# Attention heads on 64-row halves of the TensorE array, and the first attention's keys placed by TensorE

## The chip, the cores and the metric

The kernel runs on the 8 NeuronCores of one Trainium2 chip as one program. Two cores share one of four sequences: both compute everything up to the last layer for the whole sequence of 256 rows, and in the last layer each finishes its own 128 rows. Nothing passes between cores. The metric is the device time in microseconds of the slowest core. Each core has five engines with queues of their own: TensorE (PE; PEld is its weight load), VectorE (DVE), ScalarE (ACT), GpSimd (POOL) and SyncE (SP, which issues most DMAs).

## The reference

Four layers, each a cross attention and a feed-forward part, both added to the stream x after a layer normalisation:

```python
x = x + _L0_xattn_ref(_layernorm(x), ctx_1024, mask, Wq, Wk, Wv, Wo)   # 16 heads of 8, 512 keys
x = x + _L0_ffn_ref(_layernorm(x), ...)        # 8 experts, hidden 512, gelu, top 2
x = x + _L1_xattn_ref(ctx_1024, _layernorm(x), ...)   # allowed = key // 4 <= query
x = x + _L1_ffn_ref(_layernorm(x), ...)        # 8 experts, hidden 352, gated, top 2
x = x + _L2_xattn_ref(_layernorm(x), ctx_1024, key mask, attention mask, ...)
x = x + _L2_ffn_ref(_layernorm(x), ...)        # 8 experts, hidden 256, gated
x = x + _L3_xattn_ref(_layernorm(x), ctx_1024, ctx_1024, ...)
x = x + _L3_ffn_ref(_layernorm(x), ...)        # convolution, self attention, 8 experts, hidden 512
```

Each cross attention is, for 256 queries, 512 keys, model width 128 and 16 heads of width 8:

```python
scores = jnp.einsum('bhqd,bhkd->bhqk', q, k) / jnp.sqrt(jnp.float32(D_HEAD))
scores = jnp.where(mem_mask, scores, -jnp.inf)
attn = jax.nn.softmax(scores, axis=-1)
out = jnp.einsum('bhqk,bhkd->bhqd', attn, v)
```

## The kernel before, in words

**Tiling and blocks.** Rows are worked in tiles of 128: two tiles of queries (t = 0, 1), four of keys. The program is a chain of blocks with a barrier of all engines between them: `first_attention` (the attention a = 0: keys, queries, all of tile 0 and the first half of tile 1's scores), then `experts(l)` for l = 0, 1, 2. Each of these holds the experts of layer l for both tiles, what is left of attention l for tile 1, the keys of the next attention (`prep` = l + 1), all of its tile 0 and a part of its tile 1. Then come `self_attention` (a = 4, 256 keys, 128 own rows) and `experts(3)`.

**How a head is multiplied.** Keys and queries are cut into three bf16 parts each (high, middle, low), and six products of parts make one product of fp32 quality. A head has 8 features, so its contraction has 6 x 8 = 48 rows. Heads go in pairs: `QOP[:, p, :]` holds both queries of pair p, head m at rows 48m to 48m + 47, then one row of ones (row 96) and four rows for the negated row maximum (high and low part for each head). `KOPS[:, a % 2, p, m, :]` is a key operand for each head: its own 48 rows filled, the other head's rows zero, the row 96 with the key mask, two shift rows of -1. So every score product contracts all 128 rows. The zeros are set once in the first block (`cleared`).

**The parts of an attention.** `turn`, `kept`, `project`, `high`, `cut` turn a tile of x, project it and cut it into parts. `place` (L564) gathers the parts into the operand by matmuls with the 0/1 table `PLACE_Q`; `placed` copies them out. `scores` (L581) multiplies queries by keys, one matmul of 512 columns a head, `maxima` (L783; L780 where a mask is added) takes the row maximum on DVE, alternating between two banks. For every four heads `parts` (L437, L439) cuts the maxima into two bf16 parts on POOL, `shift` (L599) transposes them on PE, and `shifted` (L719) copies the rows into QOP on ACT. `scores_t` (L626) makes the transposed scores of a pair with the maximum already subtracted, eight matmuls of 128 columns; `exps` (L733) takes the exponential of 1024 columns on ACT; `sums` (L649) multiplies by the values in column tiles of 32, four heads side by side; `rows`, `divide`, `cols`, `out` finish. In the third attention (a = 2) a mask is first put into the bank by two matmuls of 512 columns (L622), in the causal tile (a = 1, t = 0) small staircase matmuls (L630) follow each product. Transposes of shift and rows, the output columns and rows share PSUM bank 7, in a fixed order (`turns`).

**How keys get to their rows.** The three parts (`k_hi`, `k_mid`, `k_lo` in `KPARTS`) are stored to DRAM (L370) and read back into their rows of KOPS by six transfers (`keys_place`, L380), all from SyncE's queue. In the first block two more transfers write the -1 rows and one the mask row, and the expert weights (L890) come behind the six in the same queue. The self-attention places its keys by TensorE (L1634, copies L1583) instead.

**What sets the order.** In the expert blocks and the first block a planner (`Steps`) gets each step's predecessors and a cost from tables (`PE_US` and others) and writes a fixed order for each engine. In the first block the keys, their cuts and the normalisation stand outside the planner in an order written by hand.

## Time and profile before

| what | us |
|---|---|
| median of three runs | 372.14 (371.83 to 384.49) |
| profiled execution, span of its slowest core (core 5) | 386.6 |
| the same execution, core 2 | 368.4 |
| TensorE busy on core 2 | 300.2 |
| VectorE busy on core 2 | 215.1 |
| ScalarE busy on core 2 | 188.4 |

The profiled execution's own time is known as the span of its slowest core. The cores do the same work with other data. Six of them had a lower granted TensorE clock in this execution; cores 2 and 3 (368.4 and 368.9 us) are near the median of the runs, so rows are read from core 2. Busy times of TensorE count each matmul until its last result is written, though the next one starts earlier. The distance between the starts of two matmuls tells what one costs.

### The profile page before, as it was taken

To read this page: it belongs to the slowest core of one execution; us is meant where nothing else is said; L and a number is where in the kernel's file an instruction comes from. 1 tells how busy PE (TensorE), PEld (TensorE's weight loads), DVE (VectorE), ACT (ScalarE), POOL (GpSimd) and SP (SyncE) were. 2 spreads that over 40 slices of the span, in tenths; PEclk is the share of its full clock that TensorE was granted. 3 is DMA by queue.
4 is the path that set the end of the run, shared out by engine and by line. 5 is a ranking of instruction groups with operands and counts; after the bars stand their busy time and mean duration, and the time that the engine had idled before them with its cause. 6 is when DMAs were issued, how large, how long until landed. Compare 5 with 4: busy or idle time off the path is not lost. (4 is left out here: it accounts for less than half of the span.)

```text
span 386.6 us, 8778 instructions; the slowest of 8 cores (368.4 to 386.6 us)
## 1 busy us (share of the span) xinstructions
PE 322.4 (83%) x3278; PEld 248.5 (64%) x3278; DVE 215.7 (56%) x677; ACT 189.3 (49%) x400; POOL 72.4 (19%) x160
## 2 busy tenths in 40 slices
PE   3616857999799989999899997999799987598695
PEld 2512536977398847978599663876478745385494
DVE  8605755364963576473876346671599492243322
ACT  2221635788167616368134633447336746167263
POOL 9600006010270105000110101501040010001200
PEclk9999985999878888888888888888899999889999
DMA  3169700110048201100035200120027300000000
GB/s 90 54 162 341 216 13 28 64 35 2 3 108 261 98 2 42 66 18 3 2 104 147 80 2 0 55 68 4 2 78 239 122 2 2 2 0 2 3 0 8
DMA packets 12084, 24.41 MB, mean 63 GB/s; under 512 B 1817, under 2 KB 7434, under 8 KB 11914
## 3 DMA queue, kind: packets, MB, share of 16 engines
q1 hardware_dynamic: 12042, 23.85, 20.2%
q8 instruction: 27, 0.44, 0.5%
q14 instruction: 15, 0.12, 0.1%
HBM read 22.10 MB, written 1.64 MB: 61 GB/s over the span
## 5 line engine op out<-in xcount | busy, mean ns | idle before, releaser
L733 ACT ACTIVATE PT<-PS 128x1024 f32<-128x1024 f32 (+1 forms) x64 | 61.6, 983 | 20.8 <-PE PS L626 17.5
L1441 PE MATMUL PS<-W,H 128*128 128x128 f32 (+1 forms) x352 | 70.4, 301 | 0.1
L581 PE MATMUL PS<-KOPS,QOP 128*128 128x512 bf16 x128 | 51.0, 427 | 19.4 <-issue 9.3
L1427 PE MATMUL PS<-XNT,W 128*128 128x128 f32 (+1 forms) x384 | 64.5, 303 | 1.5 <-DVE H L1328 0.8
L783 DVE TENSOR_REDUCE NM<-PS 128x1 f32<-128x512 f32 x80 | 51.8, 683 | 21.2 <-PE PS L581 20.7
L1441 PEld LDWEIGHTS PS<-W,H 128*128 128x128 f32 (+1 forms) x352 | 58.4, 215 | 1.7 <-DVE X L1313 0.3
L1427 PEld LDWEIGHTS PS<-XNT,W 128*128 128x128 f32 (+1 forms) x384 | 56.4, 210 | 4.1 <-ACT XNT L1355 1.9
L626 PE MATMUL PS<-QOP,KOPS 128*128 128x128 bf16 (+3 forms) x512 | 43.9, 226 | 2.2 <-ACT QOP L719 1.0
L626 PEld LDWEIGHTS PS<-QOP,KOPS 128*128 128x128 bf16 x512 | 36.0, 103 | 14.0 <-issue 8.3
L1364 ACT ACTIVATE H<-PS,C 128x128 f32<-128x128 f32 x96 | 35.1, 367 | 18.0 <-PE PS L1427 10.9
L1370 ACT ACTIVATE HG<-PS 128x128 f32<-128x128 f32 (+1 forms) x80 | 22.0, 277 | 37.6 <-PE PS L1427 33.4
L649 PE MATMUL PS<-PT,V 128*32 128x128 f32 (+1 forms) x1024 | 36.0, 285 | 1.8 <-ACT OT L715 0.9
L293 POOL TENSOR_TENSOR RSTD<-VE,MINUS_HALF 128x1 f32<-128x1 f32 x20 | 10.9, 552 | 140.2 <-DVE VE L288 139.9
L581 PEld LDWEIGHTS PS<-KOPS,QOP 128*128 128x128 bf16 x128 | 12.3, 102 | 37.6 <-DVE NM L783 14.5
L437 POOL CAST HL<-NM 128x4 bf16<-128x4 f32 x36 | 7.1, 197 | 137.7 <-DVE NM L783 90.9
L649 PEld LDWEIGHTS PS<-PT,V 128*32 128x32 f32 x1024 | 27.7, 115 | 6.2 <-ACT PT L733 2.7
L1328 DVE TENSOR_TENSOR H<-PS,HG 128x128 f32<-128x128 f32 (+1 forms) x80 | 22.1, 285 | 12.2 <-ACT HG L1370 11.7
L1427 PE MATMUL PS<-XE,W 128*128 128x128 f32 x128 | 27.9, 316 | 0.3 <-DVE XE L1223 0.3
L1313 DVE SCALAR_TENSOR_TENSOR X<-PS,GA,X 128x128 f32<-128x128 f32 x48 | 16.8, 349 | 20.4 <-PE PS L1441 19.3
L1427 PEld LDWEIGHTS PS<-XE,W 128*128 128x128 f32 x128 | 22.8, 228 | 2.3 <-DVE XE L1223 1.9
L780 DVE CUSTOM_DVE_ANT_0 SEEN<-PS,NEG 128x512 f32<-128x512 f32 x32 | 21.0, 687 | 2.2 <-PE PS L581 2.2
L564 PE MATMUL PS<-QPARTS,PLACE_Q 128*128 128x128 bf16 x192 | 16.6, 251 | 5.6 <-DVE QPARTS L767 3.1
(208 smaller groups left out, 431.8 us busy)
## 6 DMA issues: line engine op xcount, KB each, us to landing
W<-in_we SPq DMA_DIRECT2D x16, 512.0 KB, 7.8
W<-in_we SPq DMA_DIRECT2D x8, 544.0 KB, 5.0
W<-in_we SPq DMA_DIRECT2D x8, 384.0 KB
k_parts<-KPARTS SPq DMA_DIRECT2D x12, 128.0 KB, 1.8
KOPS<-k_parts SPq DMA_DIRECT2D x8, 192.0 KB
KOPS<-k_parts SPq DMA_DIRECT2D x8, 128.0 KB
WA<-in_wattn SPq DMA_DIRECT2D x1, 1024.0 KB
R<-in_rows SPq DMA_DIRECT2D x1, 648.0 KB
```

What stands on the lines that cost most here:

```text
L581: pe.matmul(bank(2 + i % 2), QOP[:, i // 2, t * P:(t + 1) * P], KOPS[:, a % 2, i // 2, i % 2, :], start=True, stop=True).then_inc(s["score ...
L626: ins = pe.matmul(o[:, x:x + P - q0], KOPS[:, a % 2, p, m, k * P:(k + 1) * P], QOP[:, p, t * P + q0:(t + 1) * P], start=(a != 2), stop=Tru ...
L649: ins = pe.matmul(bank(6)[32 * j:32 * j + 32, q0:P], V[:, a % 2, k, 9 * h:9 * h + 32], PT[:, (NP * t + h // 2) % 8, y:y + P - q0], start=( ...
L733: act.activation(filled(PT[:, u % 8, :]), filled(PS[u % 2 * 2][:, :]), ACT.Exp, scale=SCALE)\
L780: dve.tensor_tensor_reduce(SEEN[:, c % 2, :], x, NEG2[:, t, :] if a == 2 else NEGC[:, :], 1.0, NEG * 4, ALU.add, ALU.max, m).then_inc(s["m ...
L783: dve.tensor_reduce(m, x, AX.X, ALU.max).then_inc(s["maxed"], 1)
L1313: dve.scalar_tensor_tensor(rows_out[:, t, :], bank(4 + r % 2)[:, 0:P], GA[6][:, t, e:e + 1], rows_out[:, t, :], ALU.mult, ALU.add).then_in ...
L1328: dve.tensor_tensor(H[0:z, n % 4, :], bank(UPS[n % 3])[0:z, P:2 * P], HG[0:z, n % 2, :], ALU.mult).then_inc(f["h_made"], 1)
L1364: act.activation(H[:, n % 4, :], bank(UPS[n % 3])[:, 0:P], ACT.Relu if final else ACT.Gelu, bias=col(f"b1_{l}", nch * rounds[r][1] + c)).t ...
L1370: act.activation(HG[0:z, n % 2, :], bank(UPS[n % 3])[0:z, 0:P], ACT.Gelu if l == 1 else ACT.Silu).then_inc(f["acted"], 1)
L1427: ins = pe.matmul(bank(UPS[u % 3])[0:z, i * P:(i + 1) * P], W[:, e, w:w + z], x, start=True, stop=True)
L1441: pe.matmul(bank(4 + r % 2)[:, 0:P], H[0:z, u % 4, :], W[0:z, e, down0 + c * P:down0 + (c + 1) * P], start=(c == 0), stop=(c == nch - 1)). ...
```

## The change

- A head's operand now takes 64 rows: head m of a pair lies on rows 64m to 64m + 63, with a row of ones (row 0 of the half), two shift rows (1, 2) and 48 rows of parts from row 3. `KOPS` has no index for the head any more, and a score product reads 64 rows of both operands (`head_rows`), which makes it a tile of 64 rows of the array.
- `scores_t` alternates between the two heads of a pair. In the causal tile the staircase matmuls come after all products of the pair, in the self-attention likewise tile by tile.
- The shift rows are transposed for each head (four transposes for four heads instead of two). ACT copies the first head's rows, DVE the second's (`shifted_v`, a new step); `scores_t` waits for both.
- In the first block TensorE places the keys: for each pair one matmul of the mask row with `PICK`, three with `PLACE_K`, and a copy by ACT. The transfers through DRAM, the clearing of KOPS and the -1 rows' transfers of that block go. The -1 rows come from `EXTRA`, added in the copy.
- The first block's order is made by the planner too. The weights of the first attention come in four transfers (two from ACT's queue), and six matmuls of 512 columns run before the key product.
- The query copies of the later attentions lose their addend. The self-attention copies two pairs at once and takes one maximum a head.

```diff
-        KOPS = sb("KOPS", [P, 2, NP, 2, SK], BF16)
+        KOPS = sb("KOPS", [P, 2, NP, SK], BF16)
...
+        def head_rows(m, n=USED):
+            return slice(HALF * m, HALF * m + n)
...
-                pe.matmul(bank(2 + i % 2), QOP[:, i // 2, t * P:(t + 1) * P], KOPS[:, a % 2, i // 2, i % 2, :],
+                rows = head_rows(i % 2)
+                pe.matmul(bank(2 + i % 2), QOP[rows, i // 2, t * P:(t + 1) * P], KOPS[rows, a % 2, i // 2, :],
                           start=True, stop=True).then_inc(s["scored"], 1)
...
                 for j in range(GROUP // 2):
-                    ins = pe.transpose(bank(7).bitcast(BF16)[ONE_ROW:ONE_ROW + SHIFT_ROWS, j * P:(j + 1) * P],
-                                       HL[:, t, GROUP // 2 * g + j, :], IDB[:, :], tile_position=(0, ONE_ROW))
+                    for m in range(2):
+                        ins = pe.transpose(bank(7).bitcast(BF16)[head_rows(m, SPECIAL), j * P:(j + 1) * P],
+                                           HL[:, t, GROUP // 2 * g + j, m, :], IDB[:, :], tile_position=(0, HALF * m))
...
                 pe.wait_ge(s["x_read"], turn["shift", t, p // 2] + 1)
+                pe.wait_ge(s["shifted"], NG * t + p // 2 + 1)
...
+                for k, (x, q0) in enumerate(places):
+                    for m, o in enumerate(heads):
+                        rows = head_rows(m)
+                        ins = pe.matmul(o[:, x:x + P - q0], KOPS[rows, a % 2, p, k * P:(k + 1) * P],
+                                        QOP[rows, p, t * P + q0:(t + 1) * P], start=(a != 2 and k == 0), stop=True,
...
-                     query_bank(a, t).rearrange("p (j n) -> p j n", j=NP // 2), IDF[:, ONE_ROW:ONE_ROW + 1])\
+                     query_bank(a, t).rearrange("p (j n) -> p j n", j=NP // 2), None if a else EXTRA[:, 0:1])\
...
+            def shift(t, g):
+
+                dve.wait_ge(s["x_made"], turn["shift", t, g] + 1)
+                rows = head_rows(1, SPECIAL)
+                dve.tensor_copy(QOP[rows, GROUP // 2 * g:GROUP // 2 * (g + 1), t * P:(t + 1) * P],
+                                bank(7).bitcast(BF16)[rows, 0:GROUP // 2 * P]
...
-                    dve.memset(KOPS[:, 0, 0:NP // 2, :, :].rearrange("c p m n -> c (p m n)").bitcast(F32), 0.0)\
-                       .then_inc(s["cleared"], 1)
...
-                    keys_place(sp, s, a, SK)
...
+                        act.activation(KOPS[:, a % 2, p, :], bank(K_BANKS[p % len(K_BANKS)]), ACT.Identity,
+                                       bias=EXTRA[:, 1:2]).then_inc(s["k_copied"], 1)
...
+                    pe.wait_ge(s["consts"], 1)
+                    for _ in range(6):
+                        ins = pe.matmul(bank(1), IDB[:, :], SPECIALS[:, :], start=True, stop=True)
...
+                        pe.matmul(o, PICK[:, :], MROW[:, :], start=True, stop=False, skip_group_check=True)
+                        for part in range(3):
+                            ins = pe.matmul(o, PLACE_K[:, p, part, :], KPARTS[:, part, :], start=False, stop=(part == 2),
+                                            skip_group_check=True)
```

**Where the order moves.** First, TensorE at the start of the first block, before: L310 and L314 make keys and values, L545 turns x, L549 projects, L564 places queries, L581 is the score product.

```order
1 L310 MATMUL PS<-CTX,WA 128x512
2 L314 MATMUL PS<-WA,CTX 128x128 x4
3 L545 MATMUL PS<-IDF,XN 128x128 x2
4 L549 MATMUL PS<-XNT,WA 128x128 x2
5 L564 MATMUL PS<-QPARTS,PLACE_Q 128x128 x48
6 L581 MATMUL PS<-KOPS,QOP 128x512 x6
```

The same place after the change, from the first key step to the first scores: L1096 and L1098 are a key step, L591 places queries, L609 is the score product.

```order
11 L1098 MATMUL PS<-KPARTS,PLACE_K 128x512 x3
12 L591 MATMUL PS<-QPARTS,PLACE_Q 128x128 x12
13 L1096 MATMUL PS<-MROW,PICK 128x512
14 L1098 MATMUL PS<-KPARTS,PLACE_K 128x512 x3
15 L1096 MATMUL PS<-MROW,PICK 128x512
16 L1098 MATMUL PS<-KPARTS,PLACE_K 128x512 x3
17 L591 MATMUL PS<-QPARTS,PLACE_Q 128x128 x12
18 L1096 MATMUL PS<-MROW,PICK 128x512
19 L1098 MATMUL PS<-KPARTS,PLACE_K 128x512 x3
20 L1096 MATMUL PS<-MROW,PICK 128x512
21 L1098 MATMUL PS<-KPARTS,PLACE_K 128x512 x3
22 L609 MATMUL PS<-KOPS,QOP 128x512 x2
```

Six of the eight key steps and two of the four query placings now stand ahead of the first scores, and the other two of each among the scores.

Second, TensorE in the third attention's tile 0, inside the second expert block, before: L622 puts the mask into a bank, L626 multiplies one head (four key tiles), L599 transposes shifts, L545 turns the next rows.

```order
512 L622 MATMUL PS<-NEG2T,IDB 128x512
513 L626 MATMUL PS<-QOP,KOPS 128x128 x4
514 L622 MATMUL PS<-NEG2T,IDB 128x512
515 L626 MATMUL PS<-QOP,KOPS 128x128 x4
516 L599 MATMUL PS<-IDB,HL 5x128 x2
517 L545 MATMUL PS<-IDF,XN 128x128
```

The same place after the change (L652 mask, L658 both heads of a pair, L628 shifts, L568 the next rows).

```order
443 L652 MATMUL PS<-NEG2T,IDB 128x512 x2
444 L658 MATMUL PS<-QOP,KOPS 128x128 x8
445 L652 MATMUL PS<-NEG2T,IDB 128x512 x2
446 L658 MATMUL PS<-QOP,KOPS 128x128 x8
447 L628 MATMUL PS<-IDB,HL 3x128 x4
448 L568 MATMUL PS<-IDF,XN 128x128
```

The masks of both heads now come first and the eight products, in turns between the heads, behind them; the shift transposes are four.

Third, TensorE among the experts of tile 1 in the second expert block, after the change (before it stands alike, with L581, L1427 and L1441): L1529 and L1543 are the experts' two products.

```order
402 L1543 MATMUL PS<-W,H 128x128
403 L609 MATMUL PS<-KOPS,QOP 128x512
404 L1529 MATMUL PS<-XNT,W 128x128 x2
405 L1529 MATMUL PS<-XNT,W 96x128 x2
406 L1543 MATMUL PS<-W,H 128x128 x2
407 L1529 MATMUL PS<-XNT,W 128x128 x2
408 L1543 MATMUL PS<-W,H 128x128
409 L609 MATMUL PS<-KOPS,QOP 128x512
```

A score product stands alone between matmuls of full rows, as before, but it is now one of 64 rows.

## Rows read from the trace of the kernel before

**Rows 1.** The list of cores: span, then mean granted TensorE clock.

```profile
core 2: 368.4 us, clock 0.934
core 5: 386.6 us, clock 0.881
```

**Rows 2.** Windows of core 2 by block; the first line names the columns.

```profile
core 2: us, PE busy (x) PEld busy (x) DVE busy (x) ACT busy (x) POOL busy (x), PEclk, DMA share, GB/s
0.00:31.60 31.60, 10.90 (x65) 8.15 (x66) 14.54 (x27) 7.05 (x13) 15.06 (x36) 0.86 0.39 111
31.60:59.40 27.80, 20.01 (x227) 11.00 (x229) 18.98 (x41) 10.74 (x17) 2.68 (x10) 0.81 0.59 178
59.40:141.80 82.40, 74.45 (x846) 60.05 (x850) 50.62 (x160) 51.11 (x114) 19.82 (x34) 0.91 0.22 70
141.80:223.40 81.60, 74.90 (x822) 59.60 (x828) 55.06 (x193) 42.79 (x95) 12.61 (x28) 0.99 0.19 55
223.40:314.60 91.20, 78.92 (x940) 59.73 (x947) 58.19 (x203) 49.58 (x97) 17.08 (x37) 0.98 0.19 61
```

**Rows 3.** Timeline of core 2, first block: start us, us it took, instruction, idle before.

```profile
3.26 0.29 POOL L920 CAST IDB<-IDF 128x128 bf16<-128x128 f32 x1
...
4.83 2.05 PE L310 MATMUL PS<-CTX,WA 128*128 128x512 f32 x2 [4.83 <-DMA WA<-in_wattn]
...
11.62 0.69 DVE L338 TENSOR_TENSOR KPARTS<-KREST,KPARTS 128x512 bf16<-128x512 f32 x1 [0.52 <-ACT KPARTS L354]
...
12.88 9.82 SPq L380 DMA_DIRECT2D KOPS<-k_parts  x6
...
16.29 3.54 PE L564 MATMUL PS<-QPARTS,PLACE_Q 128*128 128x128 bf16 x32 [3.05 <-DVE QPARTS L767]
...
21.19 0.84 PE L564 MATMUL PS<-QPARTS,PLACE_Q 128*128 128x128 bf16 x12 [1.36 <-ACT QOP L715]
...
31.34 0.63 PE L581 MATMUL PS<-KOPS,QOP 128*128 128x512 bf16 x1 [9.30 <-issue]
31.58 4.08 DVE L783 TENSOR_REDUCE NM<-PS 128x1 f32<-128x512 f32 x6 [14.17 <-remote]
...
59.42 1.28 ACT L1380 ACT_TABLE_LOAD   x1 [4.68 <-PEq L866]
```

**Rows 4.** Timeline of TensorE on core 2 in the first expert block.

```profile
85.75 0.61 PE L626 MATMUL PS<-QOP,KOPS 128*128 128x128 bf16 x8
...
128.35 0.18 PE L630 MATMUL PS<-STAIR,IDB 128*128 128x32 bf16 x1
128.46 0.28 PE L599 MATMUL PS<-IDB,HL 128*5 128x128 bf16 x2
128.66 0.23 PE L626 MATMUL PS<-QOP,KOPS 128*128 128x128 bf16 x1
...
129.16 0.18 PE L630 MATMUL PS<-STAIR,IDB 128*128 128x32 bf16 x1
129.27 0.76 PE L649 MATMUL PS<-PT,V 128*32 128x128 f32 x32
```

**Rows 5.** Windows of core 2 in the expert blocks, columns as in rows 2.

```profile
86.00:92.00 6.00, 5.99 (x141) 5.01 (x138) 2.57 (x9) 5.87 (x10) 0.51 (x3) 1.00 0.01 3
...
190.00:200.00 10.00, 9.89 (x84) 9.31 (x85) 7.33 (x27) 4.55 (x14) 0.40 (x2) 1.00 0.63 187
205.00:215.00 10.00, 9.86 (x183) 7.46 (x184) 3.47 (x10) 5.96 (x8) 0.00 (x0) 1.00 0.01 3
```

**Rows 6.** Groups by line, core 2: count, busy us, mean ns, idle before.

```profile
L733 ACT ACTIVATE PT<-PS 128x1024 f32<-128x1024 f32 (+1 forms) x64 | 61.1, 984 | 16.7 <-PE PS L626 13.8 <-PE PS L630 2.1
L783 DVE TENSOR_REDUCE NM<-PS 128x1 f32<-128x512 f32 x80 | 51.8, 683 | 20.5 <-remote 16.8 <-PE PS L581 3.2
...
L719 ACT ACTIVATE QOP<-PS 5x256 bf16<-5x256 bf16 x32 | 12.1, 377 | 15.7 <-PE PS L599 15.0
...
L813 DVE TENSOR_SCALAR QOP<-PS,IDF 128x512 bf16<-128x512 f32 x12 | 9.0, 751 | 11.7 <-PE PS L564 11.7
...
L1541 DVE TENSOR_REDUCE NM<-PS 128x2 f32<-128x512 f32 x8 | 5.4, 690 | 4.2 <-PE PS L1648 4.2
```

More of the change, by code:

```diff
@@ L517, in turns, with shifts_to @@
                     turn[a][tuple(step)] = len(turn[a])
+        def shifts_to(turn, step):
+            return sum(x[0] == "shift" and turn[x] < turn[step] for x in turn)
         def key_tiles(a, t):
@@ new lines, in rest @@
+                    def rest():
+                        dve.wait_ge(s["c"], 16)
+                        keys_rest_vector(dve, s, a, SK, bank(4))
+                    own = {"n_stats": stats, "n_scale": lambda t: norm_scale(dve, first, X, XN, t, t + 1),
+                           "k_rest_v": rest, "k_low_v": lambda: keys_low_vector(dve, s, SK)}
+                    do = attention_vector(dve, a, s, None, chain, turn[a])
+                    for whose, what, *where in order["dve"]:
+                        if whose == "f":
+                            own[what](*where)
+                        else:
+                            do(what, *where)
@@ L992, in _ @@
+                    own = {"k_high": high, "k_mid": lambda: keys_middle(act, s, SK), "k_copied": copied, "v_kept": values}
+                    do = attention_scalar(act, a, s, turn[a])
+                    for whose, what, *where in order["act"]:
+                        if whose == "f":
+                            own[what](*where)
+                        else:
+                            do(what, *where)
                 @block.tensor
                 def _(pe):
-                    pe.wait_ge(s["ctx"], 16)
@@ L1004, in first_attention @@
+                    own = {"keys": keys, "values": values, "k_set": k_set}
+                    do = attention_tensor(pe, a, s, s, None, turn[a])
+                    for whose, what, *where in order["pe"]:
+                        if whose == "f":
+                            own[what](*where)
+                        else:
+                            do(what, *where)
             return s, turn[a]
@@ L1488, in put_row @@
                 return time
-            for p in range(NP):
-                put_row(OWN_LAGS["pair"] * p, p, "place", "placed")
-                shifted = put_row(OWN_LAGS["pair"] * p, p, "scores", "maxima")
-                if p % 2:
-                    u = p // 2
-                    end = put_row(shifted, u, "parts", "shift", "shifted", "scores_t", "exps", "sums", "summed", "rows",
-                                  "divide")
+            for u in range(NG):
+                put_row(2 * OWN_LAGS["pair"] * u, u, "place", "placed")
+                for p in (2 * u, 2 * u + 1):
+                    shifted = put_row(OWN_LAGS["pair"] * p, p, "scores", "maxima")
+                end = put_row(shifted, u, "parts", "shift", "shifted", "scores_t", "exps", "sums", "summed", "rows",
+                              "divide")
             put_row(end, 0, "cols", "c_kept", "out")
```

377 lines of the change are left out of this document (220 added, 157 removed).

## The prediction

> **What bounds the kernel now.** I read the list of cores first. The slowest core of the profiled execution, core 5, took 386.6 us at a granted clock of 0.881, while core 2 took 368.4 us at 0.934 [rows 1]. The median of three runs is 372.14 us, so core 2 is the ordinary case, and about 3.7 us (372.1 less 368.4) lie outside its span. Every sum below is made on core 2, and its result is taken off 372.1.
>
> The busy times by block come next [rows 2]. In the first 31.6 us TensorE works 10.9 us. In the three expert blocks it is busy 74.5 of 82.4, 74.9 of 81.6 and 78.9 of 91.2 us, so these 255 us are TensorE's. The timeline of the start says why the first stretch is so empty [rows 3]. The last part of the keys is cut at 11.62 + 0.69 = 12.3 us. Then the queue of SyncE issues six transfers that place it, in 9.82 us from 12.88, and the first score product runs at 31.34, when they have landed. VectorE makes its first maximum at 31.58. Between 12.3 and 31.3 us the only work for the result is the placing of queries; everything that needs keys waits for memory. The next block's first table load stands at 59.42, so the first block is 59.4 us long.
>
> **The first block: the keys placed by TensorE.** The six transfers are replaced by 8 steps of one mask matmul and three placing matmuls of 512 columns, each step copied out by ScalarE. Before the first step the same chain stands as today: keys, high part, rest, middle, low. It loses one thing and gains one. Six warming matmuls of 512 columns now run before the key product. At this point the array runs at 1.2 GHz: 32 placing matmuls of 128 columns took 3.54 us, about 107 ns each, and twelve at 21.19 took 0.84, which is (0.84 - 0.22)/11 = 56 ns each, the pace of 2.4 GHz [rows 3]. At 107 ns for 128 columns six times 512 columns are 2.6 us. The identity in bf16 is ready at 3.26 + 0.29 = 3.5 us [rows 3], and after the change about then too, so they end at 6.0, and the key product begins 1.2 us later than its 4.83. In exchange VectorE no longer clears half of KOPS ahead, and one tile is normalised before the keys' rest is cut instead of two. I take k_lo at 11.4 us, 0.9 earlier than now.
>
> From there TensorE's written order counts: six key steps and two query placings stand ahead of the first scores. At 2.4 GHz (56 ns for 128 columns, so 0.22 us for 512) a step is 4 x 0.22 = 0.88 us and a query placing 12 x 0.056 = 0.67, together 6.6 us. ScalarE beside it copies 4 key pairs and 2 query halves first, each near the 0.69 us of a 512-column operation, with a handover each, so 5 to 6 us. That gives scores at 18.0. At 1.2 GHz throughout, the 6.6 us double, and scores begin at 24.6. Since TensorE is busy from 3.5 us on nearly without a hole, I take the fast level for most of it and the first maximum at 19.0: **12.6 us earlier** than 31.58 (bounds 7.0 and 13.6).
>
> What follows is 27.8 us long today, at a mean clock of 0.81 [rows 2], with 24 maxima of 683 ns (16.4 us) as its backbone [rows 6]. VectorE there gets a second copy of every shift row. No row shows that operation; the nearest are ScalarE's own copy of such a piece, 377 ns [rows 6], and nothing. I take 0.3 us, four times on the way, +1.2. The last four key copies and the second tile's query placings now lie inside this stretch, beside the first maxima. The gain is that the array is already at 2.4 GHz when it starts, where today the long wait leaves it at the low level; I put it at 2.0 us (between 0 and 4). Together -0.8, and **the first block gives -13.4 us** (bounds -16 and -7). The expert weights are now requested right behind the inputs instead of behind the six transfers (12.88 + 9.82 = 22.7 us), so the earlier end of the block doesn't wait for them.
>
> **Score products as two row tiles.** Today a head's product uses all 128 rows, of which half hold zeros. After the change it uses 64 rows, and two heads can lie in the array together. I weigh three pieces.
>
> Transposed scores: a pair's eight matmuls take 0.61 us for x8 with the last one's tail of 0.22, so (0.61 - 0.22)/7 = 56 ns each [rows 4]. If the two heads overlap, four steps of 56 replace eight: 0.22 us less for each pair of heads. That tiles side by side do overlap here is shown by the sums, where 32 matmuls in column tiles pass in 0.76 us, 17 ns apart for up to 128 columns [rows 4]. The bounds are 0 and 0.22; I take 0.21.
>
> Changes of the tiling: this is the price. In the rows of the second attention [rows 4] the last 32-column matmul of full rows begins at 128.35 and the column-tiled transpose at 128.46; such a matmul is followed by the next of its kind 0.025 to 0.03 us later, so the change costs 0.08. Two transposes of 56 ns begin at 128.46 and the next full matmul at 128.66: 0.20 less 0.11, again 0.09. At 129.16 and 129.27 the same 0.11 stands before the sums. A change thus costs 0.09 us each way. The order of TensorE's instructions holds 30, 32 and 40 changes between full and column-tiled work in the three expert blocks before. Counting 64-row products as a third kind, there are 71, 86 and 96: 151 more, since a lone score product between expert matmuls is entered and left. No row shows a change to 64-row tiles; the bounds are 0 and, if every change also bares a weight load, about 0.2. I take 0.09, the row of column tiles.
>
> The Trainium skill has a rule that speaks against this change: "TensorEngine Tiling (Array Packing)", section Key Properties, says that changing the tiling mode, not just the tile, drains the engine. For column tiles this trace agrees, with the 0.09 us above; for rows no run here shows it yet. By that rule the changes are paid as summed below, without it they are free.
>
> What of this lies on the path is read from stretches [rows 5]. From 86 to 92 us both TensorE (5.99 of 6.00) and ScalarE (5.87) are full: exponentials of 984 ns a pair bound it, so faster products give nothing there and the additional changes fit into what they save. From 190 to 200 us, the experts of the second block's second tile, TensorE has 9.89 of 10.00 and VectorE 7.33: there every change is paid. From 205 to 215 (9.86 against ScalarE's 5.96) the masked pairs are TensorE's too. There each pair now goes from mask to heads and back, two changes for 0.18 against 0.21 saved, so nearly nothing is left. Going through the order with these three patterns, I count 91 of the additional changes in stretches that TensorE fills: 22 in the first expert block, 32 in the second, 37 in the third. 91 x 0.09 = **+8.2 us**. Pairs in such stretches: 16 of the third attention and 8 of the fourth at 0.21, and 8 of the causal tile at 0.10 (its pieces are short), **-5.8 us**.
>
> Waits and copies: a pair's transposed scores now wait for two engines' shift copies. VectorE's stands behind a maximum of up to 0.68 us [rows 6] in its queue, and bank 7, the column and row transposes of the same attention, are held by it. In the stretches where scores of the next tile are still made this bares some 0.2 us, about 8 times: +1.5 (0 to 5). VectorE's query copies lose their addend; 751 ns [rows 6] becomes perhaps 700, twelve times, -0.6 (0 to -1).
>
> **The self-attention.** Its key placing has the same matmuls, in four copies instead of eight. Eight maxima of 690 ns over two heads become sixteen over one. If half the time of one is its length and a tenth of a microsecond is fixed, that is 16 x 0.40 instead of 8 x 0.69, 0.9 more, with 6 more changes (0.5), partly beside one another: **+0.9** (-1 to +3).
>
> **The sum**: -13.4 + 8.2 - 5.8 + 1.5 - 0.6 + 0.9 = -9.2; 372.1 - 9.2 = 362.9, called 363.0.
>
> **The rivals.** (1) The forecast, 363: chance 0.50. (2) Going to 64-row tiles costs nothing, because only column tiles make the array empty: the 8.2 us fall away, 354.8. For it: no row shows the change. Against it: column tiles pay both ways. 0.17. (3) The two heads run one after another, since each matmul brings its own weights of 128 columns: the 5.8 us are not saved, 368.8. Against it: a matmul of 32 columns with 128 columns of weights passes in 25 to 30 ns [rows 4], so two loads fit into 56. 0.15. (4) The array stays at 1.2 GHz while it places the keys: scores begin at 24.6, 5.6 us later than taken, 368.6. 0.13. (5) **Slower than before**: a change to row tiles costs 0.25 us, because the array is emptied and the next weights can only then be loaded. Place: the lone score products between expert matmuls. 91 x 0.16 more = 14.6, which makes 377.6. It decides from a price of 0.09 + 9.2/91 = 0.19 us. 0.05; against it stands the 0.09 of every such row here.
>
> **How the numbers follow.** About 2% (7.4 us) is what a measurement can tell from no change, so faster means under 364.7. Case 1 spreads by some 4 us either way through the start and the waits, and two thirds of it lie below: 0.33. Case 2 all, 0.17. Cases 3 and 4 seldom, 0.05. That is 0.55 faster, 0.42 the same, 0.03 slower. A tenth is left out below 353 (case 2 with a quicker start) and a tenth above 372 (case 5, or 3 and 4 together).
>
> **What would show it.** The first score product at 18 to 19 us; copies of keys by ScalarE at 0.69; the first barrier at 46 instead of 59.4. Eight transposed score matmuls in some 0.25 us instead of 0.45. A gap of 0.11 us at each change from expert to score product. The three expert blocks together about 3 us longer than 255.2. It is wrong if the first block ends after 50 us, or if the expert blocks shrink: then row tiles are free, or TensorE did not bound them.

## The result and the profile after

| | before | after |
|---|---|---|
| time, us | 372.2 (371.83 to 384.49, 4 runs) | 380.61 (378.77 to 381.88, 4 runs) |
| ratio of after to before, 95% interval | | 1.0211 (1.0168 to 1.0254) |
| median span of a core, us | 368.4 | 375.4 |
| first block, us (core 2; core 3 after) | 59.4 | 49.0 |
| three expert blocks together, us | 255.2 | 269.9 |

The change makes the kernel 2.1% slower (1.7 to 2.5%), where 363.0 was forecast. In many executions some cores have a lower granted clock whatever the kernel, so experiments are compared by their **span**, the median over all cores within 2% of the kernel's shortest one (before: 368.3 to 368.7 throughout), while the ratios are of whole times, and those of e10, e11 and e13 come from executions in which most cores of both kernels had the lower clock. The time of the slowest core lies 3.5 to 5 us over the span. The expectations below are given in times, those of e14 and e15 in spans.

The list of cores after, which answers to [rows 1]:

```profile
core 2: 376.8 us, clock 0.872
core 3: 372.9 us, clock 0.879
```

Windows of core 3 by block, as [rows 2]: the start up to the first score product, the rest of the first block, three expert blocks.

```profile
core 3: us, PE busy (x) PEld busy (x) DVE busy (x) ACT busy (x) POOL busy (x), PEclk, DMA share, GB/s
0.00:18.20 18.20, 13.73 (x70) 6.57 (x70) 8.20 (x27) 8.65 (x15) 9.12 (x33) 1.00 0.82 240
18.20:49.00 30.80, 23.93 (x272) 12.92 (x271) 19.95 (x45) 14.23 (x23) 2.67 (x10) 0.75 0.32 94
49.00:134.70 85.70, 77.68 (x866) 58.39 (x866) 53.11 (x168) 50.20 (x114) 19.25 (x33) 0.88 0.21 68
134.70:223.30 88.60, 82.61 (x844) 59.66 (x844) 58.22 (x201) 42.49 (x95) 12.58 (x28) 0.90 0.17 50
223.30:318.90 95.60, 84.03 (x971) 56.56 (x971) 62.31 (x215) 48.17 (x97) 16.99 (x37) 0.89 0.17 58
```

The clock column reads 1.00 for the whole start. The stretch behind it is 30.8 us long where 27.8 stood, at 0.75: about half of it at 1.2 GHz. The expert blocks grew by 3.3, 7.0 and 4.4 us, at 0.88 to 0.90 where [rows 2] has 0.91, 0.99 and 0.98. Transfers (a DMA share of 0.21, 0.17 and 0.17 in the expert blocks, where [rows 2] has 0.22, 0.19 and 0.19) are no part of it.

Timeline of core 3 in the first block, as [rows 3]:

```profile
3.45 2.74 PE L1073 MATMUL PS<-SPECIALS,IDB 128*128 128x512 bf16 x6 [3.45 <-POOL IDB L969]
5.98 1.24 PE L312 MATMUL PS<-CTX,WA 128*128 128x512 f32 x2
...
9.58 0.69 DVE L340 TENSOR_TENSOR KPARTS<-KREST,KPARTS 128x512 bf16<-128x512 f32 x1 [0.44 <-ACT KPARTS L356]
...
10.45 0.38 PE L1096 MATMUL PS<-MROW,PICK 1*128 1x512 bf16 x1
10.76 0.82 PE L1098 MATMUL PS<-KPARTS,PLACE_K 128*128 128x512 bf16 x3
...
11.68 0.69 ACT L1055 ACTIVATE KOPS<-PS,EXTRA 128x512 bf16<-128x512 f32 x1 [0.76 <-PE PS L1098]
...
18.21 0.39 PE L609 MATMUL PS<-KOPS,QOP 51*128 51x512 bf16 x2
18.63 1.29 DVE L820 TENSOR_REDUCE NM<-PS 128x1 f32<-128x512 f32 x2 [6.66 <-PE PS L609]
...
49.05 1.28 ACT L1482 ACT_TABLE_LOAD   x1 [4.99 <-PEq L930]
```

First scores at 18.21, first maximum at 18.63, a key copy 0.69: as forecast. On the way two misses cancel, and that was luck. The last part of the keys is cut at 9.58 + 0.69 = 10.3 us, 1.1 earlier than taken: the key product takes 1.24 us behind the six warming matmuls, where it took 2.05 in [rows 3]. (The six themselves take 2.74 us, the pace of 1.2 GHz, although the clock column reads 1.00 there.) And the six key steps and two query placings take 18.21 - 10.45 = 7.8 us instead of 6.6. The mask matmul on one row is a tile of its own: it begins at 10.45 and the placing one at 10.76, 0.31 later instead of 0.22, and it is left and entered eight times.

Timeline of TensorE on core 3 in the first expert block, which answers to [rows 4]:

```profile
67.71 0.39 PE L1529 MATMUL PS<-XE,W 128*128 128x128 f32 x2
68.03 0.39 PE L609 MATMUL PS<-KOPS,QOP 51*128 51x512 bf16 x1
68.34 0.49 PE L1543 MATMUL PS<-W,H 128*128 128x128 f32 x2
...
79.79 0.62 PE L658 MATMUL PS<-QOP,KOPS 51*128 51x128 bf16 x16
```

A lone score product holds the array from 68.03 to 68.34, 0.31 us for a matmul of 0.22: leaving costs 0.09. The same three steps on core 2 of e1 (an experiment below), where the lone product has 128 rows:

```profile
66.69 0.39 PE L1550 MATMUL PS<-XE,W 128*128 128x128 f32 x2
66.92 0.38 PE L617 MATMUL PS<-KOPS,QOP 128*128 128x512 bf16 x1
67.13 0.39 PE L1564 MATMUL PS<-W,H 128*128 128x128 f32 x2
```

Their distances are 0.23 and 0.21 us, against 0.32 and 0.31 on 51 rows: entering costs 0.09 too.

Sixteen transposed products of two pairs pass in 0.62 with a tail of 0.22, (0.62 - 0.22)/15 = 27 ns each against 56 in [rows 4]: two heads do lie in the array together.

Groups by line, core 2, as [rows 6]:

```profile
L820 DVE TENSOR_REDUCE NM<-PS 128x1 f32<-128x512 f32 x80 | 52.3, 685 | 17.7 <-PE PS L609 17.4
L658 PE MATMUL PS<-QOP,KOPS 51*128 51x128 bf16 (+3 forms) x512 | 27.8, 237 | 1.0 <-DVE QOP L826 0.6 <-DVE X L1415 0.4
...
L826 DVE COPY QOP<-PS 3x256 bf16<-3x256 bf16 x32 | 9.3, 289 | 9.4 <-PE PS L628 8.5
L858 DVE CAST QOP<-PS 128x512 bf16<-128x512 f32 x12 | 8.3, 692 | 11.3 <-PE PS L591 11.3
...
L1648 DVE TENSOR_REDUCE NM<-PS 128x1 f32<-128x256 f32 x16 | 6.1, 420 | 4.6 <-PE PS L1769 4.4
```

Every duration that the sum took is there: 289 ns for VectorE's shift copy (0.3 taken), 692 for a query copy (700), 420 for a maximum over one head (400). So no operation takes much longer than was thought. The loss must sit in what these pieces do to the rest.

### The profile page after: what moved, and what is told of

It reads as the page before. It is cut to its first block and busy times, and to the rows that moved or that the text cites. A ratio compares the mean times of both kernels' runs of the same rounds, so it can differ in the third digit from the quotient of the medians.

```text
span 376.8 us, 9023 instructions; the slowest of 8 cores (372.9 to 377.0 us)
## 1 busy us (share of the span) xinstructions
PE 326.8 (87%) x3364; PEld 226.8 (60%) x3364; DVE 221.2 (59%) x722; ACT 188.6 (50%) x404; POOL 66.0 (18%) x156
## 5 line engine op out<-in xcount | busy, mean ns | idle before, releaser
L1543 PE MATMUL PS<-W,H 128*128 128x128 f32 (+1 forms) x352 | 66.5, 287 | 0.2
L1529 PE MATMUL PS<-XNT,W 128*128 128x128 f32 (+1 forms) x384 | 61.3, 290 | 0.5 <-ACT XNT L1457 0.4
L609 PE MATMUL PS<-KOPS,QOP 51*128 51x512 bf16 x128 | 47.2, 426 | 11.0 <-DVE NM L820 5.4
L1543 PEld LDWEIGHTS PS<-W,H 128*128 128x128 f32 (+1 forms) x352 | 52.3, 197 | 4.4 <-issue 2.0
L1529 PEld LDWEIGHTS PS<-XNT,W 128*128 128x128 f32 (+1 forms) x384 | 52.2, 198 | 4.5 <-ACT XNT L1457 1.7
L683 PE MATMUL PS<-PT,V 128*32 128x128 f32 (+1 forms) x1024 | 39.4, 301 | 3.4 <-ACT OT L751 2.2
L683 PEld LDWEIGHTS PS<-PT,V 128*32 128x32 f32 x1024 | 30.0, 122 | 8.7 <-issue 4.0
L609 PEld LDWEIGHTS PS<-KOPS,QOP 51*128 51x128 bf16 x128 | 10.7, 95 | 33.3 <-DVE NM L820 15.8
L658 PE MATMUL PS<-QOP,KOPS 51*128 51x128 bf16 (+3 forms) x512 | 27.8, 237 | 1.0 <-DVE QOP L826 0.6
L658 PEld LDWEIGHTS PS<-QOP,KOPS 51*128 51x128 bf16 x512 | 18.3, 103 | 14.4 <-issue 10.8
L1529 PE MATMUL PS<-XE,W 128*128 128x128 f32 x128 | 26.7, 304 | 0.0
L1529 PEld LDWEIGHTS PS<-XE,W 128*128 128x128 f32 x128 | 21.0, 213 | 2.4 <-DVE XE L1325 1.5
```

The source lines that it names most:

```text
L609: pe.matmul(bank(2 + i % 2), QOP[rows, i // 2, t * P:(t + 1) * P], KOPS[rows, a % 2, i // 2, :], start=True, stop=True).then_inc(s["scored ...
L658: ins = pe.matmul(o[:, x:x + P - q0], KOPS[rows, a % 2, p, k * P:(k + 1) * P], QOP[rows, p, t * P + q0:(t + 1) * P], start=(a != 2 and k = ...
L683: ins = pe.matmul(bank(6)[32 * j:32 * j + 32, q0:P], V[:, a % 2, k, 9 * h:9 * h + 32], PT[:, (NP * t + h // 2) % 8, y:y + P - q0], start=( ...
L1529: ins = pe.matmul(bank(UPS[u % 3])[0:z, i * P:(i + 1) * P], W[:, e, w:w + z], x, start=True, stop=True)
L1543: pe.matmul(bank(4 + r % 2)[:, 0:P], H[0:z, u % 4, :], W[0:z, e, down0 + c * P:down0 + (c + 1) * P], start=(c == 0), stop=(c == nch - 1)). ...
```

## The experiments

Two ladders lead from before to after. The first takes row tiles out of the changed kernel and puts them back piece by piece, the second adds pieces of the change to the kernel before.

| kernel | span | changes of tiling in the order | ratio of times to before |
|---|---|---|---|
| before | 368.4 | 128 | |
| after | 375.4 | 313 | 1.0211 (1.0168 to 1.0254) |
| e1 full rows | 367.3 | 144 | 0.999 (0.9956 to 1.0023) |
| e2 e1 + changes | 389.2 | 497 | 1.0567 (1.0506 to 1.0627) |
| e3 after, head by head | 375.0 | 313 | 1.0227 (1.0152 to 1.0303) |
| e4 after + filler | 384.6 | 368 | 1.0457 (1.0408 to 1.0507) |
| e8 e1, mask on full rows | 366.5 | 128 | |
| e9 e1, pairs alone as row tiles | 365.8 | 228 | 0.9984 (0.9945 to 1.0022) |
| e14 e9 + changes | 370.4 | 318 | |
| e6, e13 before + keys by TensorE | 357.6, 358.3 | 128 | 0.9707 (0.9647 to 0.9767) |
| e7 before + second copy, plan, waits | 377.0 | 128 | |
| e10 before + copy alone | 370.3 | 128 | 1.0023 (0.998 to 1.0066) |
| e11 before in e7's order | 372.8 | 128 | 1.0103 (1.0041 to 1.0166) |
| e12 after, both copies by ScalarE | 381.6 | 321 | |
| e15 after in another order | 374.1 | 315 | |

The count leaves out 12 changes around the experts' gates and biases, which every kernel has.

**e1: row tiles undone.** The queries stand twice: copy m holds head m in its half of the rows and zeros in the other. The edit, cut to its core:

```diff
-        QOP = sb("QOP", [P, NP, SQ], BF16)
+        QOP = sb("QOP", [P, 2, NP, SQ], BF16)
-  pe.matmul(bank(2 + i % 2), QOP[rows, i // 2, t * P:(t + 1) * P], KOPS[rows, a % 2, i // 2, :],
+  pe.matmul(bank(2 + i % 2), QOP[:, i % 2, i // 2, t * P:(t + 1) * P], KOPS[:, a % 2, i // 2, :],
```

> The changed kernel with its row tiles undone and all else kept (keys placed by TensorE, the planned first block, each head's rows in one half, two engines copying the shifts). Every score product takes all 128 rows again; the other head's half is zero in the queries, of which there are two copies now, so each of the query copies becomes two over 64 rows, one by VectorE and one by ScalarE. Theory 'changes' (the additional changes of tiling, 0.1 us each, nearly all on the path) and theory 'clock' (64-row products and overlapped heads leave the array less busy, the granted clock falls oftener, and work that TensorE bounds runs at half speed) both say that the expert blocks go back to about the 255 us of before and the time to 360 to 364 us. A third theory, 'copies' (the second shift copy, the changed order and the handovers of bank 7 cost it) says that it stays over 375. 'Clock' expects some 50 us at the low level, where the changed kernel has about 90.

Measured: 367.3, a time of 371.2: that of before, neither 360 to 364 nor over 375. Windows of core 2, first block behind the start, then the expert blocks:

```profile
18.20:48.20 30.00, 21.84 (x274) 12.52 (x272) 21.48 (x47) 14.19 (x24) 2.70 (x10) 0.95 0.32 94
48.20:131.80 83.60, 72.39 (x866) 56.68 (x866) 52.45 (x168) 51.84 (x118) 19.30 (x33) 0.95 0.22 69
131.80:216.50 84.70, 77.00 (x844) 61.58 (x844) 57.21 (x201) 44.26 (x99) 12.62 (x28) 0.97 0.18 53
216.50:309.90 93.40, 78.08 (x971) 57.94 (x971) 61.90 (x215) 50.07 (x101) 17.10 (x37) 0.99 0.19 59
```

Two things show. The clock is back: 0.95 where the changed kernel had 0.75 in the same work, and over the stretch from 18.2 to 48 us all eight cores have 0.94 to 0.96 here and 0.76 to 0.79 there. So the low clock comes with the row tiles. But the expert blocks sum to 261.7, still 6.5 over 255.2: a second cost has nothing to do with row tiles.

**e2: changes of tiling alone.** The small product stands ahead of all 128 lone score products and 64 pairs of the four cross attentions; the 96 and 48 of the expectation leave the fourth out. Against e1:

```diff
+  pe.matmul(bank(2 + i % 2)[:, 0:8], QOP[rows, i % 2, i // 2, t * P:(t + 1) * P],
+            KOPS[rows, a % 2, i // 2, 0:8], start=True, stop=True)
   pe.matmul(bank(2 + i % 2), QOP[:, i % 2, i // 2, t * P:(t + 1) * P], KOPS[:, a % 2, i // 2, :],
```

> e1_full_rows with the changes of tiling put back and nothing else of the row tiles: ahead of each of the 96 lone score products of the first three attentions, and of each of their 48 pairs of transposed ones, stands one product on 51 rows with 8 columns, whose result is overwritten. The heads still run one after another on 128 rows, so the array has the work of before. Theory 'changes': 12 to 18 us over e1_full_rows. Theory 'clock': 3 to 8 us over e1_full_rows, with the low level not longer than there.

Measured: 21.9 over e1, for 353 more changes in the order: 21.9/353 = **0.062 us each**, two thirds of the 0.09 that a change costs in a full stretch, with what the small products themselves cost included. The windows of core 2 say that little of it is the clock:

```profile
52.00:140.90 88.90, 81.73 (x914) 63.52 (x914) 53.29 (x168) 52.99 (x118) 19.29 (x33) 0.92 0.20 65
140.90:230.00 89.10, 83.32 (x892) 65.40 (x892) 57.97 (x201) 45.03 (x99) 12.62 (x28) 0.98 0.16 50
230.00:330.80 100.80, 89.58 (x1035) 65.06 (x1035) 62.72 (x215) 51.09 (x101) 17.14 (x37) 0.97 0.16 55
```

"Changes" was right for this kernel, and even under-estimated it (12 to 18 us). It can't be all of the changed kernel, whose clock is lower with far fewer changes.

**e3: one head after the other; e4: a filler.** e3, cut to its core:

```diff
-  for k, (x, q0) in enumerate(places):
-      for m, o in enumerate(heads):
+  for m, o in enumerate(heads):
+      for k, (x, q0) in enumerate(places):
```

> The changed kernel with the transposed products of a pair issued head by head instead of alternately, so that two heads no longer lie in the array together. Every change of tiling stays. Theory 'changes': the overlap is lost, 3 to 6 us slower than the changed kernel, 384 to 387. Theory 'clock': the array is busier in the exponentials' stretches, the low level gets shorter than 90 us, and the time is 374 to 381.

Measured: 375.0, no difference, at the same clock. The timeline of TensorE on core 2 says why this decides nothing:

```profile
79.61 0.64 PE L658 MATMUL PS<-QOP,KOPS 51*128 51x128 bf16 x16
```

The products still pass at (0.64 - 0.22)/15 = 28 ns. Issued head by head they run as fast as alternately, so the edit didn't take the overlap away. The time of 379.6 lies in the range of "clock" without supporting it, since the clock stayed where it was.

e4, its one line:

```diff
+  pe.matmul(heads[0], IDB[:, :], SPECIALS[:, :], start=True, stop=True, skip_group_check=True)
```

> The changed kernel with one additional 128-row product of 512 columns (0.22 us at 2.4 GHz) ahead of each of the 48 pairs of transposed products, overwritten by them. Theory 'clock': the low level gets shorter by 20 us or more; where ScalarE's exponentials set the pace the addition costs nothing, and the time is 374 to 380. Theory 'changes': the clock is no part of it, the additions cost 0.22 us in the two thirds that TensorE bounds, and the time is 386 to 392.

Measured: 384.6, 9.2 over the changed kernel. The line runs for the 64 pairs of all four attentions, not for 48: 64 x 0.22 = 14.1, and two thirds of that, the share that the expectation gives to TensorE, are 9.4. It also adds 55 changes of tiling. The mean clock of a core rose only from 0.866 to 0.894 to 0.883 to 0.908. Full-row work added at these places is for the most part paid, and buys little of the clock back.

**e8 and e9: mask on full rows; row tiles for the pairs alone.** e8 makes PICK and MROW 128 rows high, rows 1 to 127 of MROW zero:

```diff
-        PICK = sb("PICK", [1, P], BF16)
+        PICK = sb("PICK", [P, P], BF16)
```

> e1_full_rows with the mask matmul of each of the eight key steps on 128 rows instead of one (the other rows are zero), which takes 16 changes of tiling out of the first block. At 0.06 to 0.1 us each, 1.0 to 1.6 us faster than e1_full_rows if TensorE sets the pace of the key steps; nothing if ScalarE's copies of 0.69 us do.

Measured: the first block ends at 46.1 instead of 48.2, by more than the 16 changes promise, but the span is only 0.8 shorter. The window behind it, core 2, shows where the rest went:

```profile
46.10:131.60 85.50, 73.58 (x860) 59.67 (x866) 53.85 (x168) 52.24 (x118) 19.33 (x33) 0.92 0.21 68
```

85.5 us at 0.92 for what took 83.6 at 0.95. The gain was given back there; why the low stretch falls otherwise isn't shown.

e9 against e1, the line cut at its end:

```diff
-  ins = pe.matmul(o[:, x:x + P - q0], KOPS[:, a % 2, p, k * P:(k + 1) * P], QOP[:, m, p, ...
+  ins = pe.matmul(o[:, x:x + P - q0], KOPS[rows, a % 2, p, k * P:(k + 1) * P], QOP[rows, m, p, ...
```

> e1_full_rows with row tiles for the transposed products alone (two heads alternate, as in the changed kernel); the lone score products keep 128 rows. 228 changes of tiling stand in its order, 144 in e1_full_rows and 313 in the changed kernel. From e2_changes_only a change costs (393.75 - 371.24)/(497 - 144) = 0.064 us. Theory 'changes': 84 x 0.064 = 5.4 us more, less what the overlap of two heads gives (0 if it is worth nothing, as e3_one_head_at_a_time suggests), 375 to 377. Theory 'overlap pays': 369 to 372.

Measured: 365.8, 1.5 less than e1 with 84 changes more and TensorE's order the same. At e2's price the changes cost 84 x 0.062 = 5.2, so the overlap gives 1.5 + 5.2 = **6.7 us** (5.8 at the 0.051 that e14 gives below). And everything else of the row tiles, 375.4 - 365.8 = **9.6 us**, belongs to the lone score products.

**e14: are those 9.6 us changes or clock?** Where a run of lone products would be entered and left by a change of its own, a product of 8 columns on 51 rows stands ahead of it; the lone products keep 128 rows.

```diff
+  if (a, "scores", t, i) in entered:
+      pe.matmul(bank(2 + i % 2)[:, 0:8], QOP[rows, i % 2, i // 2, t * P:(t + 1) * P],
+                KOPS[rows, a % 2, i // 2, 0:8], start=True, stop=True)
```

> e9_pairs_only with about the changes of tiling that the changed kernel has (330 in its order against 313 there and 228 in e9_pairs_only): where a run of lone score products would be entered and left by a change of its own, one product on 51 rows with 8 columns stands ahead of it. The lone products themselves keep 128 rows. Median spans of undisturbed cores so far: e9_pairs_only 365.8, the changed kernel 375.4, and 0.062 us for a change by e2_changes_only. Theory 'changes': 102 x 0.062 = 6.3 up to the whole 9.6 us, so 372 to 376. Theory 'clock has its share': 371 to 373 here, with 20 to 30 us less at the low level than the changed kernel, and the 3 us up to 375.4 are what the emptier array of the 51-row products costs. If it stays under 369, the changes are not what the lone products cost.

Measured: 370.4, a little under both ranges. The edit adds 90 changes to e9 (the 330 of the expectation counts the 12 that the other figures leave out), and they are 4.6 of the 9.6, 0.051 us each. With 5 changes more than the changed kernel it is still 5.0 faster, and this is what its expert blocks look like on core 0 (span 369.8):

```profile
48.00:133.10 85.10, 74.98 (x879) 56.33 (x879) 52.49 (x168) 52.09 (x118) 19.25 (x33) 0.94 0.21 68
133.10:219.30 86.20, 79.12 (x861) 58.87 (x861) 57.80 (x201) 44.47 (x99) 12.59 (x28) 0.96 0.17 52
219.30:313.30 94.00, 80.77 (x984) 55.70 (x984) 62.29 (x215) 50.33 (x101) 17.02 (x37) 0.95 0.17 59
```

0.94 to 0.96 against 0.88 to 0.90. The lone products on 51 rows take the clock down, the same products on 128 rows don't, and that goes with the other 5.0 us. From the shares, an estimate: the expert blocks spend some 59 us at 1.2 GHz in the changed kernel (269.9 us at 0.89) and 27 here (265.3 at 0.95), which at half the speed would cost up to 16 us where 4.6 were measured, so much of it is hidden or made up for elsewhere. The two kernels also differ in the doubled query copies, which add work to e14, and in their order, but little: leaving out the small products, TensorE's orders differ in 81 of 2324 places. e15 below, with 269 places changed, keeps the low clock (0.878 and 0.885 on its two cores of 375.6 and 375.4 us), so the order is not what takes it down.

What did TensorE do before the clock fell? Windows of the first block, the changed kernel (core 3) above, e14 (core 0) below:

```profile
18.00:26.00 8.00, 7.31 (x62) 3.17 (x62) 5.75 (x10) 4.11 (x7) 0.79 (x4) 1.00 0.98 294
26.00:38.00 12.00, 11.71 (x153) 6.97 (x151) 7.75 (x16) 7.27 (x11) 0.79 (x4) 0.57 0.19 51
...
18.00:26.00 8.00, 7.27 (x50) 3.11 (x48) 5.25 (x8) 4.51 (x8) 0.40 (x2) 1.00 0.99 301
26.00:38.00 12.00, 10.33 (x186) 5.90 (x186) 10.49 (x21) 7.21 (x13) 1.19 (x6) 1.00 0.19 44
```

Up to 26 us both have the full clock and the same busy time, 7.31 and 7.27 of 8.00 us. Then one falls to 1.2 GHz for most of 12 us (0.57), the other doesn't (1.00). All eight cores of the changed kernel have 0.57 to 0.61 in this window; of e14's six cores with spans of 366 to 371 us four have 1.00, one 0.86 and one 0.72.

**e6 and e13: the start alone, on the kernel before.** Sixteen steps, one a head, so no mask matmul and no row tile; heads and shift copies stay, and so does TensorE's order in the expert blocks. e13 is e6 once more. Cut to its core:

```diff
-                    keys_place(sp, s, a, SK)
+                        for part in range(3):
+                            ins = pe.matmul(bank((0, 1, 4)[h % 3]), PLACE_K[:, h // 2, h % 2, part, :], KPARTS[:, part, :],
+                                            start=(part == 0), stop=(part == 2), skip_group_check=True)
+                        act.activation(KOPS[0:ONE_ROW, 0, h // 2, h % 2, :], bank((0, 1, 4)[h % 3])[0:ONE_ROW, :],
+                                       ACT.Copy).then_inc(s["k_copied"], 1)
```

> The kernel before with one part of the change alone: the keys of the first attention are placed by TensorE, head by head (16 steps of three placing matmuls of 512 columns and one copy by ScalarE each), behind six warming matmuls; the rows of the shift and of the mask still come by transfers. Heads keep 128 rows, the shifts one copy, the expert blocks their order. Theory 'separate': the start gives 8 to 11 us wherever it is built in, and the changed kernel lost them in the expert blocks, so 361 to 365 us with the three expert blocks at 255 to 257. Rival 'conserved': a shorter first block comes back as longer expert blocks (another clock, weights that land in them), 369 to 373.

> The same kernel as e6_keys_alone, for an interval: its two undisturbed runs were 361.57 and 360.83 against 372.1 of before. Theory 'separate': 360 to 363, a ratio of 0.965 to 0.975. Its first block was 47.3 us against 59.4, its expert blocks 82.4, 81.6 and 91.7 against 82.4, 81.6 and 91.2 on the same core.

Measured: spans 357.6 and 358.3, as times 361 to 362, ratio 0.9707: "separate" holds. Windows of core 2:

```profile
0.00:47.30 47.30, 35.83 (x344) 20.85 (x349) 33.85 (x67) 27.02 (x46) 17.80 (x46) 0.98 0.51 154
47.30:129.70 82.40, 74.50 (x846) 60.08 (x850) 50.76 (x160) 51.01 (x114) 19.74 (x34) 0.91 0.21 70
129.70:211.30 81.60, 74.95 (x822) 59.60 (x828) 55.08 (x193) 42.73 (x95) 12.58 (x28) 0.99 0.18 55
211.30:303.00 91.70, 79.50 (x940) 59.76 (x947) 58.31 (x203) 49.57 (x97) 17.00 (x37) 0.97 0.19 60
```

12.1 us off the first block, and the expert blocks to within 0.5 us those of [rows 2]. "Conserved" falls here. This version beats both kernels: the half of the change that was good stood alone.

**e7, e10, e11: the second engine's shift copy.** e7 gives the kernel before a copy of 5 x 256 by VectorE into a scratch buffer, TensorE's wait for it, and the plan made with it. Cut to its core:

```diff
+                add((a, "shifted_v", t, g), (a, "shift", t, g))
-        HANDED = {"shift": "shifted", ...
+        HANDED = {"shift": "shifted_v", ...
+                pe.wait_ge(s["shifted"], NG * t + p // 2 + 1)
```

> The kernel before with one cost of the change alone: beside each of ScalarE's shift copies in the first three attentions VectorE makes a copy of the same size (5 rows, 256 columns) into a scratch buffer, ahead of it the wait for the same transposes, and TensorE waits for both engines before it makes the transposed products or uses the bank again; the order of all steps is worked out with this step in it, as in the changed kernel. Changes of tiling: 128, as before. Theory 'copies': e1_full_rows has its expert blocks 6 to 7 us longer than before for this reason, so 377 to 380 us. Rival: those 7 us come from the doubled query copies of e1_full_rows, then 372 to 374 here.

Measured: span 377.0, 8.6 over before, with no row tile in it (as a time about 381.5, over the 377 to 380 expected). Windows of core 3, the expert blocks:

```profile
58.70:142.10 83.40, 72.95 (x850) 58.75 (x850) 52.02 (x168) 50.52 (x114) 19.91 (x34) 0.94 0.22 70
142.10:226.20 84.10, 77.55 (x828) 61.56 (x828) 57.09 (x201) 42.78 (x95) 12.62 (x28) 0.96 0.17 53
226.20:321.60 95.40, 81.51 (x947) 61.29 (x947) 61.81 (x215) 49.83 (x97) 17.11 (x37) 0.95 0.17 58
```

262.9 us, about the 261.7 that e1 had, without e1's doubled query copies: the second cost is found. e10 keeps the copy, drops waits and plan; e11 keeps the plan, drops the copy and its waits.

> e7_two_copies was 9.4 us slower than before in its two undisturbed runs (381.57 against 372.1). It differs from before by three things at once: VectorE's copy, TensorE's wait for it, and the order of all steps, which the planner works out anew with the step in it. Here is the copy alone: VectorE makes it behind its wait for the transposes, nobody waits for it, and the order of the other steps is that of before (TensorE's differs by 8 lines of 2260). Theory 'order': 372 to 374. Theory 'waits': 373 to 375, the rest in the waits. Theory 'head of the queue' (VectorE stands still until the transposes have come, and the maxima behind it are late): 378 to 382.

> The kernel before in the order of steps that e7_two_copies has, word for word on every engine, without VectorE's copy and with before's waits. Theory 'order' (the planner, given one more step ahead of each group of transposed products, puts everything around them otherwise, and this order is the worse one): 378 to 382. Theories 'waits' and 'head of the queue': 371 to 374.

Measured: the copy alone costs 1.9, the order alone 4.4, both ratios agreeing in sign (that of e10 is not clear of 1). As times these are about 374 and 377: e10 is at the edge of "order" and "waits", and e11 lies between its two ranges, so the order is the largest of the parts measured and not the whole. 1.9 + 4.4 = 6.3 of 8.6; the remaining 2.3 are the waits, or the pieces acting together. The copy in e10's trace, core 4:

```profile
L795 DVE COPY SCRATCH<-MINUS 5x256 bf16<-5x256 bf16 x32 | 7.6, 238 | 7.9 <-PE PS L605 6.8
```

32 copies of 238 ns are 7.6 us of VectorE, and some 1.9 of them reach the end. In e7 and e11, which have the same order, TensorE's differs from before's in 366 of 2238 places (compared by tiles and widths), in e10 in 4.

**e12 and e15: the same on the changed kernel.**

> The changed kernel with both shift copies made by ScalarE, one behind the other, and no such step of VectorE in the plan. Row tiles and the start stay. Theory 'order' and theory 'waits': the expert blocks lose 4 to 9 us, so 372 to 376, less what ScalarE's second copy of some 0.3 us costs where exponentials set the pace. If it stays at 379 to 382, the second engine is no cause in the changed kernel.

Measured: 381.6, 6.2 slower than the changed kernel. Its plan differs too (TensorE's order in 671 of 2324 places), so it only says that ScalarE isn't the better place. As a time it is some 386, over both ranges. It did not show that the second engine's copy costs the changed kernel anything.

> The changed kernel with one number of the plan altered, the cost of VectorE's shift copy 0.01 instead of 0.26: the same instructions and waits in another order (TensorE's differs in 926 lines of 2346), 315 changes of tiling instead of 313. By e11_order_alone an order alone is worth 4.4 us on undisturbed cores. Theory 'order': 2 us or more away from the changed kernel's 375.4, to either side. Rival: within 1 us of it, since both plans carry the same dependences.

Measured: 374.1, 1.3 us less for one altered number in the plan's table. That is under the 2 us that "order" asked for and over the 1 us of its rival: on the changed kernel the price of its order stays open.

## Why the prediction was wrong

In spans, since the experiments are in spans; forecast and measured by the prediction's own steps. The first two rows were measured on the kernel before; that they add up in the changed kernel is borne out by e1 alone, which is 1.1 us from their sum:

| step | forecast | measured | from |
|---|---|---|---|
| first block, start by TensorE | -13.4 | -10.8 | e6 less before |
| second engine's copies and waits | +1.5 | +8.6 | e7 less before |
| additional changes of tiling | +8.2 | +9.8 | 84 x 0.062, e14 less e9 |
| pairs of heads overlap | -5.8 | -6.7 | e9 less e1, and the changes |
| lone products on 51 rows, with their lower clock | 0 | +5.0 | after less e14 |
| query copies, self-attention, rest | +0.3 | +1.1 | what is left up to e1 |
| sum | -9.2 | +7.0 | |

**The start** was right in its mechanism and in the times of the first score and maximum (18.21 and 18.63 against 18 to 19), the times by two misses that cancelled. The block ended at 49.0 instead of 46. The 2.0 us taken for an array "already at 2.4 GHz" did not come: the clock was 0.75 from 18.2 to 49.0, lower than the 0.81 of [rows 2]. But the clock is the smaller part: with full rows it was 0.95, and the block still ended at 48.2. The mask matmul as a tile of one row was not seen as a change at all; taking it away (e8) shortened the block by 2.1, to the 46 of the forecast.

**The price of a change** was right: 0.09 in a full stretch, 0.31 for a lone product of 0.22. The reading "91 of 151 on the path" gave 8.2 for the expert blocks, the experiments 9.8 for the whole kernel. The rule of the Trainium skill, "TensorEngine Tiling (Array Packing)", Key Properties, that the prediction weighed is borne out for row tiles by these 0.09 us: rival 2, a free change, falls.

**The overlap** was right, 27 ns instead of 56, and so about was its worth, 5.8 forecast and 5.8 to 6.7 measured. Rival 3 falls. Rival 4 falls too: scores began at 18.21, not at 24.6.

**Copies and waits** is one of the two steps that failed. I priced 0.2 us in some eight places. What I didn't price is that a planner gets one more step with a cost and dependences, and writes another order for everything around it: 4.4 us in e11, with not one matmul, copy or wait more. The bounds of 0 to 5 for this step were too narrow. The order listing of the two programs showed these moves, and I read it for changes of tiling only.

**The clock** is the other. The forecast had the expert blocks 3 us longer; they were 14.7 longer (269.9 less 255.2). The sum kept the granted clock of before, and looked only for an array that is idle at the start (rival 4). The traces say that something else moved it: lone products on 51 rows instead of 128. The Trainium skill's "TensorE: Matmul & The Clock Gate", Part 1, says that the gate follows how busy the array has been. The busy time of the profile does not tell the two kernels apart: 7.31 and 7.27 of 8.00 us at the full clock, and behind them 0.57 and 1.00. The measurement decides. (Comparing busy times across the two clocks would mislead, since a matmul at 1.2 GHz is busy for longer.)

**The rivals.** The slower rival ended at 377.6 and came nearest, for a wrong reason: it needed 0.25 us a change, and the change costs 0.09. The two mechanisms that made the kernel slower stood in no case, so the range of 353 to 372 left them out.

What stays open: how 2.3 us of e7 divide, why e8 gave its gain back, the cost of the second copy and of the order in the changed kernel itself (e12 and e15 did not settle it), how much of the 5.0 us is the clock, and why the clock falls under products on 51 rows.

## What to carry to other kernels

Split a change into its halves before you judge it: the keys placed by TensorE were worth 3%, and were hidden by a head layout, a second copy and the order planned around it, which together cost more. A small step given to a planner is priced by the order that comes out, so compare the orders on the engine that bounds, also where nothing is added. When work is moved to a part of the array, read the granted clock of a kernel with that work beside its twin on full rows; shorter matmuls can be paid back in it.

## What the runs showed that I had not expected

- The granted clock fell with products on fewer rows, not with more idle time: 0.75 against 0.95 (e1) in the same stretch of the first block, 0.88 to 0.90 against 0.94 to 0.96 (e14) in the expert blocks, behind 8 us with the same busy time at the full clock.
- Sixteen products of 128 columns on 51 rows pass at 27 ns each when the two heads alternate and at 28 when they are issued head by head (e3). Why the second is no slower wasn't tried further.
- A product on a single row is a change of tiling like any other: 0.31 us from its start to the next one's.
- Three hundred and fifty-three changes of tiling cost 21.9 us with the clock at 0.92 to 0.98 (e2): changing the tiling so often hardly lowered it there.
